# Token weights of a mixture of experts by DMA instead of a matmul, and the order of the units around it

## The diff under test

From the fifth expert pair on (unit 10, `FAR`), the token weights of a pair no longer come from a matmul: the routing weights are transposed once into expert rows, written to DRAM, and for each pair two rows are read back, each broadcast to 64 partitions. VectorE multiplies up by them, ScalarE leaves silu in the gate's PSUM bank, and VectorE multiplies the two. Gate and up then rotate over three banks each, and down runs three units behind instead of two. Weights of these pairs are loaded and split without the 128 selector columns. The shared expert's down products stand after the routing. The loops over rounds are written out. In the first attention the mask is spread once by two matmuls, brought to SBUF by ScalarE, and added by VectorE as it brings out the key rows.

```diff
+        FAR = 10
+        def unit_banks(v):
+            k = v % 2 if v < FAR else (v - FAR) % 3
+            return k, 3 + k
+        def columns_of(q):
+            return 512 if 1 <= q <= 4 else 384
...
+                def pair_weights(q):
+                    slot = slot_of(q)
+                    for j in range(2):
+                        row = comb_rows[n][2 * (q - 1) + j:2 * (q - 1) + j + 1, :]
+                        sp.dma_start(pair_w[64 * j:64 * j + 64, slot, :], row.to_broadcast([64, T]))\
+                            .then_inc(pair_in[slot], 16)
...
+                sp.wait_ge(m_fullE, 2 * n + 2)
+                sp.dma_start(comb_rows[n], comb_f[0:m["E"], :]).then_inc(m_rows, 16)
+                sp.wait_ge(m_rows, 16 * (n + 1))
+                for q in range(5, pairs + 1):
+                    if q + 2 <= pairs:
+                        refill(q + 2)
+                    if q >= 9:
+                        sp.wait_ge(m_t, products_done(m, 2 * (q - 4) + 1))
+                    pair_weights(q)
...
+                def gate_up(v):
+                    q, c = v // 2, v % 2
+                    slot = slot_of(q)
+                    pe.wait_ge(m_w_lo, q0 + q + 1)
...
+                    elif v >= FAR + 2:
+                        pe.wait_ge(m_h, u0 + v - 2)
...
+                def turn_full(c):
+                    pe.wait_ge(m_pick, n + 1)
+                    for j in range(BH):
+                        last = nc.tensor.transpose(bank[6 + c][0:m["E"], j * P:j * P + P],
+                                                   routing(1568, 2 * BH, m["E"])[:, BH * c + j, :], ident[:, :])
+                    last.then_inc(m_full, 1)
...
+                for v in range(6):
+                    gate_up(v)
                 for c in range(2):
+                    turn_full(c)
                 for c in range(2):
                     combine_t(c)
                 pe.wait_ge(m_combE, 4 * n + 2)
+                for v in range(2, 4):
+                    weight(v)
+                for v in range(2):
+                    pe.wait_ge(m_fullE, 2 * n + v + 1)
+                    down(v)
+                for v in range(4, m["units"]):
+                    if v >= 6:
+                        gate_up(v)
+                    if v < FAR:
+                        weight(v)
+                    if v >= 5:
+                        down(v - 3)
+                for v in range(m["units"] - 3, m["units"]):
+                    down(v)
...
+                    fn(bank[g][:, :] if v >= FAR else wa[:, v % 2, :], bank[g][:, :], ACT.Silu).then_inc(m_silu, 1)
...
+                def full_out(c):
+                    rows = slice(0, m["E"])
+                    act.wait_ge(m_full, 2 * n + c + 1)
+                    fn(comb_f[rows, c * HALF:c * HALF + HALF], bank[6 + c][rows, :], ACT.Copy).then_inc(m_fullE, 1)
...
+                def far_weighed(unit):
+                    q, c = unit // 2, unit % 2
+                    slot, (_, up) = slot_of(q), unit_banks(unit)
+                    dve.wait_ge(m_u, u0 + unit + 1)
+                    dve.wait_ge(pair_in[slot], pair_fills(m, q))
+                    dve.wait_ge(m_h, u0 + unit - 1)
+                    v.tensor_tensor(wb[:, c, :], pair_w[:, slot, c * HALF:c * HALF + HALF], bank[up][:, :], ALU.mult)\
+                        .then_inc(m_t, 1)
+
+                def far_gated(unit):
+                    g, _ = unit_banks(unit)
+                    dve.wait_ge(m_silu, u0 + unit + 1)
+                    dve.wait_ge(m_t, products_done(m, unit))
+                    dve.wait_ge(m_h_lo, u0 + unit - 2)
+                    v.tensor_tensor(hidden_of(unit), wb[:, unit % 2, :], bank[g][:, :], ALU.mult).then_inc(m_h, 1)
...
             def k_rows_of(inst, n, to):
 
                 c, m_ = n // 4, n % 4
-                masked = inst == 0
-                ins = mm(to[:, :], spread_w[:, 0, m_ * P:m_ * P + P], context[:, c, :], start=True,
-                         stop=not masked)
-                if masked:
-                    ins = mm(to[:, :], mask_at[:, :], mask_neg[:, c * HALF:c * HALF + HALF], start=False, stop=True)
-                ins.then_inc(a_k, 1)
+                mm(to[:, :], spread_w[:, 0, m_ * P:m_ * P + P], context[:, c, :], start=True, stop=True)\
+                    .then_inc(a_k, 1)
...
+            pe.wait_ge(a_mask, 1)
+            for c in range(2):
+                mm(bank[5 + c][:, :], mask_at[:, :], mask_neg[:, c * HALF:c * HALF + HALF], start=True, stop=True)\
+                    .then_inc(a_mask_rows, 1)
...
+            def masked_k_rows(n):
+                c, m_ = n // 4, n % 4
+                dve.wait_ge(a_k, n + 1)
+                dve.wait_ge(a_mask_out, c + 1)
+                v.scalar_tensor_tensor(k_rows[:, m_, c * HALF:c * HALF + HALF], bank[4 + n % 3][:, :],
+                                       bias_rows[:, m_, 0:1], mask_rows[:, c, :], ALU.add, ALU.add)\
+                    .then_inc(a_k_rows, 1)
```

More of the change, by code:

```diff
@@ L114, in flamingo_kernel @@
                       for k, name in enumerate(("w_hi", "w_lo")))
-        xn_hi, xn_lo, h_hi, h_lo = (
-            nc.alloc_sbuf_tensor_at(name, [P, 2, HALF], f32r, offset=arena_at + 16384 + k * 4096)
-            for k, name in enumerate(("xn_hi", "xn_lo", "h_hi", "h_lo")))
+        xn_hi, xn_lo = (nc.alloc_sbuf_tensor_at(name, [P, 2, HALF], f32r, offset=arena_at + 16384 + k * 4096)
+                        for k, name in enumerate(("xn_hi", "xn_lo")))
+        h_hi, h_lo = (nc.alloc_sbuf_tensor_at(name, [P, 3, HALF], f32r, offset=arena_at + 4 * 12288 + k * 6144)
+                      for k, name in enumerate(("h_hi", "h_lo")))
         select2 = sb("select2", [P, 8, 2, P], bf16)
@@ L120, in flamingo_kernel @@
         comb_t = sb("comb_t", [P, T], f32r)
+        comb_f = arena[0:64, 19008:19008 + T]
+        pair_w = arena[:, 8192:12288].rearrange("p (s t) -> p s t", s=4)
+        comb_rows = [nc.dram_tensor(f"comb_rows{n}", (e, T), f32).ap() for n, e in enumerate((16, 64))]
         comb_t2 = nc.alloc_sbuf_tensor_at("comb_t2", [P, T], bf16, offset=nc.sbuf_base - 4 * T)
@@ L218, in flamingo_kernel @@
         m_x_lo = [signal("m_x_lo0"), signal("m_x_lo1")]
-        ORDER = [(0, 0), (1, 0), (0, 1), (1, 1), (2, 0), (3, 0), (2, 1), (3, 1)]
-        LAST_USE = [2, 3, 6, 7]
+        m_rows, m_pick, m_full, m_fullE = (signal(n) for n in ("m_rows", "m_picked", "m_full", "m_full_evac"))
+        pair_in = [signal(f"pair_in{s}") for s in range(4)]
         MOE = [
@@ L237, in flamingo_kernel, with slot_of, weight_fills, pair_fills @@
             MOE[1]["fill0"].append(2 + sum(1 for q in range(MOE[0]["pairs"] + 1) if (q + 3) % 4 == slot))
[L239 to L245, removed]
+        def slot_of(q):
+            return (q + 3) % 4
+        def weight_fills(m, q):
+            return 16 * (m["fill0"][slot_of(q)] + 1 + (q // 4 if slot_of(q) == 3 else (q - 1) // 4))
+        FAR = 10
+        def pair_fills(m, q):
+            return 32 * (m["n"] + (q - 5) // 4 + 1)
+        def unit_banks(v):
[3 more added lines that the diff above has]
+            return 512 if 1 <= q <= 4 else 384
+        def products_done(m, v):
+            return v - 1 + (16 if m["n"] else 0)
         def fills2(e):
@@ L332, in fill @@
             def fill(m, q):
-                sp.dma_start(ring[:, (q + 3) % 4, :], m["weights"][q]).then_inc(w_in[(q + 3) % 4], 16)
+                wide = columns_of(q)
+                sp.dma_start(ring[:, (q + 3) % 4, 0:wide], m["weights"][q, :, 0:wide]).then_inc(w_in[(q + 3) % 4], 16)
             def moe_first(m):
@@ L339, in moe_rest, with refill @@
             def moe_rest(m):
[L341 to L348, removed]
+                n, q0, pairs = m["n"], m["q0"], m["pairs"]
+                def refill(q):
+                    sp.wait_ge(m_w_lo, q0 + q - 3)
+                    fill(m, q)
+                def pair_weights(q):
[4 more added lines that the diff above has]
+                            .then_inc(pair_in[slot], 16)
+                for q in range(4, 7):
+                    refill(q)
+                sp.wait_ge(m_fullE, 2 * n + 2)
[7 more added lines that the diff above has]
+                    pair_weights(q)
             moe_first(MOE[0])
@@ L417, in moe @@
                                         ALU.subtract).then_inc(m_x_lo[1], 1)
[L418 to L431, removed]
+                rest(2)
+                hidden_rest(0)
+                hidden_rest(1)
+                rest(3)
+                for v in range(2, m["units"] - 1):
+                    hidden_rest(v)
+                    if v % 2 == 0 and v >= 4 and v // 2 + 2 <= m["pairs"]:
+                        rest(v // 2 + 2)
             quantised = [0]
@@ L695, in product @@
                     return mm(out, w_rest, x_, start=False, stop=stop)
[L697 to L703, removed]
+                def gate_up(v):
+                    q, c = v // 2, v % 2
+                    slot = slot_of(q)
+                    pe.wait_ge(m_w_lo, q0 + q + 1)
```

(179 more changed lines are left out.)

66 lines of the change are left out of this document (29 added, 37 removed).

## The computation

```python
scores = jnp.where(mask, -jnp.inf, scores)            # layer 0 attention: masked keys
...
tw = jnp.take_along_axis(scores, tidx, axis=1)        # routing: top 4 of 16 (or top 6 of 64)
tw = tw / (jnp.sum(tw, axis=-1, keepdims=True) + 1e-20)
...
g = jnp.einsum('th,eih->tei', x, gate_w)
u = jnp.einsum('th,eih->tei', x, up_w)
h = jax.nn.silu(g) * u
yo = jnp.einsum('tei,ehi->teh', h, down_w)
combine = jnp.zeros((T, E), tw.dtype).at[jnp.arange(T)[:, None], tidx].add(tw)
routed = jnp.einsum('te,teh->th', combine, yo)
shared = _mlp(hidden_states.reshape(-1, H), sh_gate_w, sh_up_w, sh_down_w)
```

## Baseline

| | |
|---|---|
| time, median of 3 | 661.92 us |
| profiled execution: its time, its span | 662.29 us, 660.5 us |
| TensorE busy, share of the span | 92% |
| VectorE, ScalarE, GpSimd busy | 58%, 58%, 34% |
| moved by DMA | 18.57 MB, mean 28 GB/s |
| from 560 to 580 us (second mixture): TensorE, VectorE, ScalarE, GpSimd busy | 20.00, 11.63, 11.97, 15.77 us |
| the same stretch: granted TensorE clock, DMA share, rate | 1.00, 0.19, 52 GB/s |

### Profiler output for the unedited kernel

The page is one execution under the profiler, slowest core; times in us unless marked ns, Lnnn a source line. Parts: engine busy times, 40 slices in busy tenths (PEclk is TensorE's granted clock), DMA queues, the critical chain, the costliest instruction groups (busy, mean ns, idle before and its releaser), DMA issues.

```text
span 660.5 us, 10851 instructions
## 1 busy us (share of the span) xinstructions
PE 607.9 (92%) x3580; PEld 407.2 (62%) x3580; DVE 385.3 (58%) x731; ACT 381.2 (58%) x754; POOL 222.9 (34%) x209
## 2 busy tenths in 40 slices
PE   8999987899998988998979998999876999999997
PEld 6467755686654446776534444567554788778785
DVE  2278848464624447774265652578577555566655
ACT  4477774555644348886724434577753465555553
POOL 4007654581000000001003340000122777788774
PEclk9999989899998999999989997699988899999999
DMA  8200001110000000000000010000010111221100
GB/s 281 80 1 2 2 0 50 32 34 14 1 1 0 0 1 1 1 1 1 1 0 24 25 48 17 1 1 2 1 32 17 50 50 61 64 64 48 48 32 33
DMA packets 9611, 18.57 MB, mean 28 GB/s; under 512 B 1856, under 2 KB 3024, under 8 KB 9440
## 3 DMA queue, kind: packets, MB, share of 16 engines
q1 hardware_dynamic: 9568, 18.01, 8.8%
HBM read 17.48 MB, written 0.52 MB: 27 GB/s over the span
## 4 chain that ended last, share of the span: by engine, by line
PE 79%; DVE 7%; issue 6%; ACT 6%; POOL 1%; ACTq 0%; DVEq 0%; POOLq 0%
PE bank L693 9%; PE bank L695 8%; PE bank L694 8%; PE bank L610 5%; PE bank L621 5%; PE bank L636 3%; PE bank L584 3%; PE bank L710 3%; PE bank L572 2%; PE bank L906 2%; ACT wa L1215 2%; PE bank L535 2%; PE bank L1050 2%; PE bank L916 2%; PE bank L1073 2%
## 5 line engine op out<-in xcount | busy, mean ns | idle before, releaser
L410 POOL TENSOR_TENSOR h_lo<-wc,h_hi 128x512 fp32r<-128x512 f32 x82 | 106.0, 1293 | 75.4 <-ACT h_hi L1279 75.0
L1271 ACT ACTIVATE wa<-bank 128x512 f32<-128x512 f32 x84 | 50.3, 599 | 85.9 <-PE bank L695 85.9
L1682 DVE TENSOR_TENSOR wb<-wa,bank 128x512 f32<-128x512 f32 x80 | 54.8, 687 | 67.7 <-PE bank L695 52.4
L693 PE MATMUL bank<-xn_hi,w_hi 128*128 128x512 f32 x168 | 69.1, 412 | 11.5 <-DVE wc L1674 6.0
L695 PE MATMUL bank<-xn_hi,w_lo 128*128 128x512 f32 x168 | 67.2, 400 | 0.0
L694 PE MATMUL bank<-xn_lo,w_hi 128*128 128x512 f32 x168 | 67.2, 400 | 0.0
L1689 DVE TENSOR_TENSOR wc<-wb,bank 128x512 f32<-128x512 f32 x80 | 54.8, 687 | 10.4 <-PE bank L710 6.0
L1279 ACT ACTIVATE h_hi<-wc 128x512 fp32r<-128x512 f32 x84 | 52.3, 624 | 13.0 <-DVE wc L1689 4.9
L1491 DVE TENSOR_REDUCE row_max<-bank 128x4 f32<-128x512 f32 x64 | 43.6, 682 | 21.3 <-PE bank L610 20.8
L1495 DVE TENSOR_TENSOR wa<-bank,row_max 128x512 f32<-128x512 f32 x64 | 44.3, 691 | 7.8 <-ACT wb L1161 4.6
L693 PEld LDWEIGHTS bank<-xn_hi,w_hi 128*128 128x128 f32 x168 | 32.5, 193 | 25.5 <-issue 13.4
(11 more groups left out here) (273 smaller groups left out, 1246.7 us busy)
## 6 DMA issues: line engine op xcount, KB each, us to landing
ring<-in_experts SPq DMA_DIRECT2D x42, 256.0 KB, 2.6
ring<-in_experts SPq DMA_DIRECT2D x8, 192.0 KB, 2.4
mats<-in_mats SPq DMA_DIRECT2D x1, 1472.0 KB, 9.9
mats<-in_mats SPq DMA_DIRECT2D x1, 832.0 KB, 6.2
mats<-in_mats SPq DMA_DIRECT2D x2, 320.0 KB, 7.9
x<-in_x_t SPq DMA_DIRECT2D x1, 512.0 KB, 4.3
context<-in_ctx_t SPq DMA_DIRECT2D x1, 512.0 KB, 4.8
select<-in_select SPq DMA_DIRECT2D x1, 512.0 KB, 10.8
```

The source lines that it names most:

```text
L410: nc.gpsimd.tensor_tensor(h_lo[:, k % 2, :], wc[:, k % 2, :], h_hi[:, k % 2, :].bitcast(f32), ALU.subtract).then_inc(m_h_lo, 1)
L693: mm(out, w, x_, start=start, stop=False)
L1271: fn(wa[:, k % 2, :], bank[k % 2][:, :], ACT.Silu).then_inc(m_silu, 1)
L1682: v.tensor_tensor(wb[:, par, :], wa[:, par, :], bank[2 + par][:, :], ALU.mult).then_inc(m_t, 1)
```

## Forecast, written ahead of the run

The prediction took TensorE as the limit of the mixtures' steady part. From 661.9 us it took 14.8 (matmuls), added 2.5 (transposes), took 1.9 (mask) and 0.7 (closing chain): 647.0 us, range 643.5 to 652.0 us.

## Measured

The edit saved 2.6% of the run time.

The changed kernel takes 643.32 us (median of 4, 642.63 to 646.96) against 661.81 us for the kernel before (median of 4), 18.5 us less. The means, 644.06 and 661.40 us, have a ratio of 0.9738 with a 95% interval of 0.9698 to 0.9778.

A forecast was written before the change was run, and what follows sets the result against it.

The forecast's parts named there:

- The main cause: Steady part of both mixtures: TensorE is the limit, and dropping one of ten matmuls makes a unit nine tenths, 2.09 us.
- the chain: Mixtures: the work from gate to the hidden remainder has some 6 us and should not stop TensorE.
- The size of the term: Mixtures from unit 10 on: 64 spreading matmuls go at 0.232 us each, 14.8 us gained, all on the path.
- GpSimd as the next limit: Mixtures: 1.293 us hidden remainder and half of 1.024 us weight remainder make 1.81 us a unit, under 2.09.
- Down three units behind: Mixtures: with down at this depth, the chain of some 6 us should not stop TensorE.
- The transposes at the start of a mixture: Eight transposes ahead of the old ones delay the routed units about 1.25 us in each mixture, 2.5 us lost.
- The end of a mixture: One more down product moves into the closing chain, about 0.7 us gained.
- The mask: First attention: eight mask matmuls go, two come back earlier, 6 x 0.31 = 1.9 us gained.
- The way to a slower kernel: Mixtures: broadcast rows arrive late at 149 GB/s, 2.37 us a unit, end near 667 us; slower by over 0.2%: 0.06.
- The sum: Whole kernel: 661.9 - 14.8 + 2.5 - 1.9 - 0.7 = 647.0 us.

## Review

### Why the forecast was right, and where its sizes were off

**The main cause.** The forecast said that TensorE is the limit of the mixtures' steady part and that leaving out one of ten matmuls a unit shortens the kernel by its time. That is what happened. In 64 units the spreading matmul is gone, and a unit of the second mixture fell from 2.31 to 2.04 us; this mixture fell from 177.2 to 163.1 us, 14.1 of the 19.4 us between the profiled executions. With a useless matmul put back in those 64 units, and all else of the change kept, the unit takes 2.27 us and the kernel 659.96 us against 643.32.

**What it needed.** The forecast gave the new order no share of its own: it only said that the chain would not stop TensorE. The runs show that the two work together (new order: what the change does in the mixtures besides taking the matmul away):

| a unit of the second mixture, us | spreading matmul there | gone |
|---|---|---|
| old order | 2.31 (661.81 us) | 2.24 (658.66 us) |
| new order | 2.27 (656.78 us, silu first) | 2.04 (643.32 us) |

The times of the new order include the mask part, those of the old order don't; the paces are free of it. The run of the new order with the spreading matmul has two pairs of banks for gate and up instead of three; the changed kernel with a useless matmul in its place has all three and takes 2.27 us too. Taken out of the old order, the matmul gives back 0.07 us of its 0.23 us a unit; the waits that the trace then shows at TensorE are for the weight remainders of GpSimd and the products of VectorE, and some for which it names no engine. The new order alone gives 0.04 us. Both give 0.27 us.

**The size of the term.** The forecast reckoned 0.232 us a unit, a tenth of a unit of 2.32 us. A matmul is 0.227 us, and the rest of the old unit in the second mixture was waiting between groups, which went as well: 0.266 us for each of 56 units. In the first mixture the old unit took 2.28 us, with hardly any such waits, and 0.24 us went for each of 8 units. Together that is 16.8 us where 14.8 us had been forecast. The Trainium skill ("TensorE: Matmul & The Clock Gate", section "Wait — 56ns, not 53.3ns?") gives 215.7 ns from start to start for back-to-back matmuls of 512 columns at 2.4 GHz; the traces here show 227 ns, with new weights for every matmul, and the traces decide.

**GpSimd as the next limit.** Forecast at 1.81 us a unit from the lengths of its operations. They stayed (1.296 and 1.020 us), and GpSimd was busy 17.57 of 20 us, 1.79 us a unit, while TensorE stayed full. Right.

**Down three units behind.** The forecast rested the safety of the chain on this depth. It isn't needed: with down two units behind the unit takes 2.05 us. Which of the other parts does it is not separated: up times the weights ahead of silu, weight remainders made earlier, a third bank for gate and up, and a third buffer for the hidden values all stayed in that run. That the order of ScalarE matters is shown: with the matmul kept and the rounding of a unit ahead of silu of the next, a round trip of rounding, silu and two products holds the unit at 2.59 us and the kernel at 683.81 us; silu first brings 2.27 us and 656.78 us. The same order on ScalarE does no harm in the changed kernel, where the product of up and the weights needs no silu and only one product is left in the round trip: 0.53 + 0.62 + 0.72 = 1.87 us, an estimate from the starts in the run at 2.59 us, and under the unit of 2.04 us. The Trainium skill (the same page, section "Architectural detail: the array is 16× 32×32, not 1× 128×128") says that ScalarE's queue is strictly first in, first out; the 2.59 us agree.

**The transposes at the start of a mixture.** Forecast: eight more transposes delay the routed units, 1.25 us in each mixture, 2.5 us lost. From the router logits to the first spreading matmul the second mixture does take 2.4 us longer (25.58 before, 28.02 after), partly since twelve matmuls of gate and up ran 0.43 us apart there, where before six of them did. But the units behind it make up for it: the spreading matmul of unit 7 starts 36.31 us after the logits before and 36.25 us after, with one down product (0.68 us) less done by then. So some 0.6 us were lost there, not 1.25; in the first mixture unit 10 came 0.3 us later with the same product less done, so some 1.0 us. The term was too large, as far as one trace can tell: the run with the old mask, which has the same code here, reached unit 10 1.9 us sooner after its logits than the changed kernel.

**The end of a mixture.** Forecast: one more down product moves into the closing chain and costs nothing there, 0.7 us gained. In the second mixture the last down product starts 3.33 us after the last matmul of up before (652.93 to 656.26 us) and 3.34 us after (633.05 to 636.39 us), with one down product more in between in place of a spreading matmul. The step holds, and in the first mixture too (3.34 and 3.33 us), where the forecast counted it once. It makes up for most of the loss at the starts.

**The mask.** Forecast: 0.31 us for each of six mask matmuls saved, 1.9 us. Measured: the value projection starts 3.25 us earlier (27.28 to 24.03 us), at a granted clock of 1.00 in both profiles. The term took the distance from the mask matmul to the next one, but the key matmuls beside it became shorter too: four key rows take 3.68 us where they took 5.49 us, so twice 1.8 us, less 0.60 us for the two that were added. With the old mask put back four key rows took 5.50 us again, which shows the cause; the whole kernel then took 644.44 us, which doesn't resolve these 3 us.

**The way to a slower kernel.** The forecast named broadcast rows that arrive late, at the 149 GB/s of one earlier load, and put the end near 667 us; that sum left out its own gains of 1.9 and 0.7 us. The rows landed 4.0 us after issue in the median and 6.5 us at most, and VectorE's product with them waited for TensorE alone. DMA moved 175 GB/s at 0.59 of its engines' time, so the 149 GB/s were no limit. No wait arose.

**The sum.** The forecast was 647.0 us. The median, 643.32 us, lies 0.2 us under the lower end of its range, the mean, 644.06 us, inside it. The terms as measured are 16.8 us for the matmuls in place of 14.8, 3.3 for the mask in place of 1.9, and 0.3 lost for the starts and ends together in place of 1.8: some 20 us. Measured are 19.4 us between the profiled executions and 18.5 us by the medians. All three sizes were off the same way, so no error hid another. What is left is smaller than the scatter of the unchanged stages and isn't explained.

### What to carry to other kernels

Where one engine is full in a steady loop, work taken off it pays at its pace from start to start, but only as far as the other engines' chain from one turn to the next is shorter than the new turn: work out that round trip (each engine in its program order) before and after, and change the order together with the work. To price a removed instruction, put one of the same length back that does nothing: if the time comes back in full, its engine's time was the cause. Price a term by the whole group's pace, not by one instruction's distance to the next.

### What the runs showed that was not expected

Code that no edit touches did not take the same time. From the second norm stage behind the first mixture to the same point ahead of the second (the 16 small matmuls of the variance), eight traces show 318.1 to 327.9 us: 322.9 in the kernel before, 321.8 after, 327.9 with down two units behind, 318.1 in the new order with the spreading matmul kept and silu first. The granted clock differs there. In the view by windows, the kernel before and then the kernel after:

```profile
420.00:430.00 10.00, 10.00 (x80) 6.95 (x79) 3.87 (x6) 4.30 (x9) 0.00 (x0) 0.50 0.01 2
```

```profile
420.00:430.00 10.00, 10.00 (x134) 7.12 (x129) 7.91 (x15) 7.48 (x15) 0.00 (x0) 1.00 0.01 2
```

The kernel before runs this piece of the third attention at 0.50, 1.2 GHz, with 80 matmuls in 10 us, and the kernel after at 1.00 with 134. From 400 to 410 us TensorE had been busy 8.09 of 10 us in the kernel before. From its second group of query rows to the norm behind it, this attention took 68.7 us before (411.60 to 480.27 us) and 61.8 us after (412.60 to 474.38 us); the unchanged stages ahead of it took 5.8 us longer after than before. The start of the kernel varies likewise: in the five traces with the new mask the value projection of the first attention starts at 24.03, 24.15, 25.19, 25.44 and 27.94 us. From 12 to 14 us the granted clock was 1.00 in the first two and 0.50 in the other three. So a difference of 2 or 3 us between two profiles of this kernel, outside the code that was changed, says nothing of the change.

A row of 4 KB read from DRAM once for each of 64 partitions, 256 KB, landed in 4.0 us in the median at a DMA share of 0.59, against 2.4 us for 192 KB of weights.
